# LayerNorm, causal attention and a quantized FFN on eight cores: prologue order, residual placement and the slots of the side work

**Trace summary.** One profiled execution on the slowest core, in us unless ns is written; L12 is line 12 of the kernel. 1 busy time (PEld: TensorE's weight loads), 2 busy tenths in 40 slices (PEclk: granted clock), 3 DMA queues, 4 the chain that ended last, 5 costly groups with the idle time before them and its releaser, 6 DMA issues.

```text
span 1911.8 us, 31661 instructions; the slowest of 8 cores (1904.5 to 1911.8 us)
## 1 busy us (share of the span) xinstructions
PE 1725.6 (90%) x8028; PEld 781.7 (41%) x8028; DVE 1328.1 (69%) x1833; ACT 897.5 (47%) x1391; POOL 1062.1 (56%) x853
## 2 busy tenths in 40 slices
PE   4597879888999977999999888888999899999998
PEld 1243334334444433444444333333444444444444
DVE  7487877787766777777777556555666586666665
ACT  2144465555555444344444466676544233333333
POOL 3362555666545466555555356666655465555556
PEclk9799989999999999999999999999999899999999
DMA  6345534445432432113321523333311754222222
GB/s 174 99 128 172 170 127 152 133 149 159 148 134 91 157 108 94 56 45 103 100 78 55 171 92 103 98 107 103 105 45 44 244 165 147 94 94 89 78 83 89
DMA packets 110669, 219.03 MB, mean 115 GB/s; under 512 B 13984, under 2 KB 21152, under 8 KB 110496
## 3 DMA queue, kind: packets, MB, share of 16 engines
q1 hardware_dynamic: 110496, 217.01, 35.0%
HBM read 153.00 MB, written 63.96 MB: 113 GB/s over the span
## 4 chain that ended last, share of the span: by engine, by line
PE 70%; ACT 8%; issue 7%; DVE 6%; DMA 4%; POOL 2%; SPq 2%; DVEq 0%; ACTq 0%; POOLq 0%
PE PB L597 10%; PE PB L606 9%; PE PB L598 9%; PE PB L608 9%; PE PB L703 9%; PE PB L653 7%; PE PB L666 7%; PE PB L684 6%; PE PB L533 4%; DMA XT<-xT 2%; DVE COL L1064 2%; DVE YP L1073 1%; ACT L852 1%; ACT TMP L808 1%; ACT SIN L852 1%
## 5 line engine op out<-in xcount | busy, mean ns | idle before, releaser
L1278 POOL TENSOR_TENSOR ACC<-ACC,TMP 128x512 f32<-128x512 f32 x496 | 637.8, 1289 | 506.7 <-ACT TMP L808 505.6
L1073 DVE SCALAR_TENSOR_TENSOR YP<-PB,CST,YP 128x512 f32<-128x512 f32 x896 | 669.9, 748 | 288.5 <-PE PB L598 168.2
L808 ACT ACTIVATE TMP<-PB,CST 128x512 f32<-128x512 f32 x496 | 336.4, 684 | 651.9 <-PE PB L608 643.7
L1090 DVE SCALAR_TENSOR_TENSOR ACC<-PB,CST,ACC 128x512 f32<-128x512 f32 x496 | 370.0, 746 | 170.2 <-PE PB L608 157.2
L597 PE MATMUL PB<-H,Q 128*128 128x512 bf16 x1024 | 391.6, 382 | 66.7 <-ACT TMP L808 41.7
L606 PE MATMUL PB<-Y,Q 128*128 128x512 bf16 x1024 | 393.2, 384 | 63.8 <-DVE YP L1073 45.2
L608 PE MATMUL PB<-Y,Q 128*128 128x512 bf16 x1024 | 393.6, 384 | 0.0
L598 PE MATMUL PB<-H,Q 128*128 128x512 bf16 x1024 | 391.7, 383 | 0.0
L666 PE MATMUL PB<-XC,BT 128*128 128x512 bf16 (+3 forms) x960 | 265.2, 353 | 0.0
L703 PE MATMUL PB<-PP,VT 128*128 128x512 bf16 (+2 forms) x960 | 264.9, 349 | 0.0
L684 PE MATMUL PB<-WV,XC 128*128 128x512 bf16 x768 | 250.8, 384 | 0.0
(11 more groups left out here) (96 smaller groups left out, 1340.3 us busy)
## 6 DMA issues: line engine op xcount, KB each, us to landing
Q<-hq SPq DMA_DIRECT2D x192, 256.0 KB, 2.9
QST<-q SPq DMA_DIRECT2D x64, 512.0 KB, 5.2
hq<-Q SPq DMA_DIRECT2D x64, 256.0 KB, 2.1
XNAT<-x SPq DMA_DIRECT2D x16, 512.0 KB, 5.9
WST<-wqk SPq DMA_DIRECT2D x16, 512.0 KB, 6.0
XT<-xT SPq DMA_DIRECT2D x32, 256.0 KB, 4.7
hR<-XT SPq DMA_DIRECT2D x32, 256.0 KB, 2.1
HRR<-hR SPq DMA_DIRECT2D x32, 256.0 KB, 4.0
```

The source lines that it names most:

```text
L808: scalar.activation(TMP[u % 2][:], PB[ffn_bank(n)][:], AF.Identity, scale=sc).then_inc(a_f2, 1)
L1073: vector.scalar_tensor_tensor(YP[K % 2][:], PB[ffn_bank(n)][:], S1[:, k * 8 + g:k * 8 + g + 1], YP[K % 2][:], ALU.mult, ALU.add).then_inc( ...
L1090: vector.scalar_tensor_tensor(ACC[:, g, :], PB[ffn_bank(n)][:], sc, ACC[:, g, :], ALU.mult, ALU.add).then_inc(v_f2, 1)
L1278: gpsimd.tensor_tensor(ACC[:, g, :], ACC[:, g, :], TMP[u % 2][:], ALU.add).then_inc(g_acc, 1)
```

**Starting point.**

- time, median of 3: 1911.81 us (1910.78 to 1914.28)
- profiled execution: 1913.31 us, span 1911.8 us on core 5
- busy: PE 1725.6 us (90%), VectorE 1328.1 (69%), GpSimd 1062.1 (56%), ScalarE 897.5 (47%)
- granted TensorE clock, mean: 0.973 on core 5, 0.970 to 0.976 over the cores
- DMA: 219.03 MB, mean 115 GB/s
- chain that ended last: PE 70%, ACT 8%, issue 7%, DVE 6%, DMA 4%

**Computes.**

```python
xn = layernorm(x)                        # x: (8, 2048, 1024) f32
# attention on xn; the softmax is over the whole causal score matrix of a batch row
q, k, v = xn @ Wq + bq, xn @ Wk + bk, xn @ Wv + bv
s = where(causal, q @ k.T / 32, -1e30)
e = exp(s - s.max(all)); att = (e / e.sum(all)) @ v
# FFN on xn, weights are int32 codes with one scale per 128 rows and column
h = layernorm(xn) * gamma + beta
y = silu(h @ dequant(fc1_q) + fc1_bias)  # 1024 -> 4096
z = y @ dequant(fc2_q) + fc2_bias        # 4096 -> 1024
# layernorm of the FFN's residual path included, the returned sum is
x = x + att + (xn + 0.5 * z)
```

**Change tried.** In the prologue the row statistics are finished before the weights, their three matmuls are placed after pieces 1 to 3 and their copies on ScalarE after pieces 2 to 4, the staging buffers of the weights go from 4 to 8, and the loads of xT follow all weight loads. The residual is no longer summed by VectorE: the normalised chunk is stored in its place, and in the last stage x and xn are both loaded and added on GpSimd. `between` gives VectorE's side operations slots of their own, one after every fourth slot (or every second when one is late); ScalarE's exponentials, their copies, the silu and the weight conversions get slots apart from each other. The ring of fc2 temporaries (TMP) goes from 2 to 4. The core of the diff:

```diff
-    PROD[_p] = (0, 6 + 17 * _r, gend("R", 1, 2) + 4 + 23 * _r, gend("R", 0, 2) + 4 + 14 * _r)[_q]
-
-EXP0 = gend("X", 0, 0) + 4
-EXPSTEP = 16
+    PROD[_p] = (0, 4 + 20 * _r, gend("R", 1, 2) + 4 + 25 * _r, gend("R", 0, 2) + 4 + 14 * _r)[_q]
+
+EXP0 = (gend("X", 0, 0) + 12) // 16 * 16 + 8.5
 WV0 = gend("B", 0, 7) + 6
 
 
 def exp_at(m):
-    return EXP0 + EXPSTEP * (m // 2) + 0.2 * (m % 2)
+    return EXP0 + 16 * (m // 2) + 0.2 * (m % 2)
+
+
+def between(wanted):
+
+    at = {}
+    pos = 0
+    for t, name, i in sorted(wanted, key=lambda e: e[0]):
+        free = max(-(-t // 4) * 4, pos + 4)
+        pos = free if free - t < 10 else pos + 2
+        at[name, i] = pos + 0.5
+    return at
...
-                act.append((n + 2.5, "silu", K))
-                pool.append((n + 4, "yl", K))
+                t = n + (2.5 if k >= NF - 2 else 6.5)
+                act.append((t, "silu", K))
+                pool.append((t + 2.7, "yl", K))
...
-                act.append((t + 3.2, "cq1", K))
-                sp.append((t + 6, "q1st", K))
+                late = 10.5 if k >= 3 else 3.2
+                act.append((t + late, "cq1", K))
+                sp.append((t + late + 2.5, "q1st", K))
...
-        sp.append((t - 4, "xtld", p))
-        dve.append((t, "xu", p))
-        dve.append((t + 0.2, "xn", p))
-        act.append((t + 1.5, "xh", p))
-        pool.append((t + 1.5, "hs", p))
-        pool.append((t + 2.5, "xl", p))
-        dve.append((t + 1.5, "res", p))
-        dve.append((t + 1.7, "col", p))
-        sp.append((t + 3, "resst", p))
-        act.append((t + 4, "hh", p))
-        pool.append((t + 6, "hl", p))
-        sp.append((t + 8, "hst", p))
...
+        extra += [(t, "xu", p), (t + 0.1, "xn", p), (t + 0.2, "col", p)]
     for q, (kind, a, b) in enumerate(GROUPS):
-        t = GEND[q] + 1
+        t = GEND[q] + 2
+        if kind == "R":
+            if b == 0 and a < 2:
+                extra.append((max(GEND[q - 1] - 7, PROD[15] + 10 if a == 1 else 513), "dg", a))
+        elif kind == "B":
+            extra.append((t + 2, "blo", (a, b)))
+        elif kind == "S":
+            extra.append((t + 3, "smax", (a, b)))
+        elif kind == "V":
+            extra.append((t, "vadd", (a, b)))
+        elif kind == "O":
+            extra.append((t - 1, "oev", a * ND + b))
+    for u in range(8, 16):
+        sp.append((4 + 8 * (u - 8), "xnat", u))
+        extra.append((20 + 8 * (u - 8), "bn", u))
+    for kt in range(ND):
+        t = WV0 + 20 * kt
+        sp.append((max(WV0, t - 30), "wvld", kt))
+        for h in range(2):
+            act.append((t + 4 * h + 2, "wvh", (kt, h)))
+            extra.append((t + 4 * h + 5, "wvl", (kt, h)))
+    at = between(extra)
+    for (name, i), t in at.items():
+        dve.append((t, name, i))
+
+    for p, t in PROD.items():
+        sp.append((t - 5, "xtld", p))
+        t = at["xn", p]
+        act.append((t + 2, "xh", p))
+        pool.append((t + 2, "hs", p))
+        sp.append((t + 1.5, "xnst", p))
+        pool.append((t + 4.5, "xl", p))
+        t = max(t + 8, at["col", p] + 1.5)
+        act.append((t, "hh", p))
+        pool.append((t + 2.5, "hl", p))
+        sp.append((t + 5, "hst", p))
...
-            dve.append((t + 0.8, "blo", (a, b)))
...
-            dve.append((t, "oev", u))
-            sp.append((GEND[q - 1] - 4, "hrld", u))
+            ld = GEND[q - 1] - (8 if a == 0 else 12)
+            sp.append((ld, "hrld", u))
+            pool.append((ld + 6, "hx", u))
             if a == 0:
-                t0 = max(t, SLOT2[3 * NF, b] + 1) + 3
+                t0 = max(at["oev", u], SLOT2[3 * NF, b] + 1) + 3
                 (dve if b % 2 == 0 else pool).append((t0, "o0add", b))
             else:
-                sp.append((GEND[q - 1] - 4, "hfld", u))
-                pool.append((GEND[q - 1] + 2, "ht", u))
-                sp.append((t + 2, "ost", u))
-    for u in range(8, 16):
-        sp.append((4 + 8 * (u - 8), "xnat", u))
-        dve.append((20 + 8 * (u - 8), "bn", u))
+                sp.append((ld + 0.2, "hfld", u))
+                pool.append((ld + 8, "ht", u))
+                sp.append((at["oev", u] + 1.5, "ost", u))
...
         act.append((t, "exp", m))
-        act.append((t + 0.5, "ph", m))
-        pool.append((t + 2, "plo", m))
-        sp.append((t + 5, "pst", m))
+        t += 4.3 if m % 2 == 0 else 9.3
+        act.append((t, "ph", m))
+        pool.append((t + 1.5, "plo", m))
+        sp.append((t + 4, "pst", m))
...
-    WST = [sb(f"WST{i}", R_AT[4] + 4096 * i, [128, D], F32) for i in range(4)]
+    WST = [sb(f"WST{i}", (R_AT[4] if i < 4 else MW_AT) + 4096 * i, [128, D], F32) for i in range(8)]
...
-    TMP = [sb(f"TMP{i}", TMP_AT + 2048 * i, [128, CW], F32) for i in range(2)]
...
+    TMP += [small(f"TMP{i}", [128, CW]) for i in (2, 3)]
+    HXR = [small(f"HXR{i}", [128, CW]) for i in range(2)]
...
-            if 4 <= ec < 7:
-                w.wait_ge(a_row, ec - 4)
-                row(3, ec - 4, PB[7]).then_inc(p_row, 1)
+            if 1 <= ec < 4:
+                w.wait_ge(a_row, ec - 1)
+                row(3, ec - 1, PB[7]).then_inc(p_row, 1)
...
-                w.wait_ge(g_acc, u - 1)
+                w.wait_ge(g_acc, u - 3)
                 w.wait_ge(p_f, n + 1)
-                scalar.activation(TMP[u % 2][:], PB[ffn_bank(n)][:], AF.Identity, scale=sc).then_inc(a_f2, 1)
+                scalar.activation(TMP[u % 4][:], PB[ffn_bank(n)][:], AF.Identity, scale=sc).then_inc(a_f2, 1)
...
+        sqrt(0)
+        sqrt(1)
         for ec in range(ND):
             w_hi(ec)
-            if ec < 2:
-                sqrt(ec)
-            if 4 <= ec < 7:
-                rowev(3, ec - 4)
+            if 2 <= ec < 5:
+                rowev(3, ec - 2)
...
-        def res(p):
-            c = 3 - p // ND
-            w.wait_ge(v_xn, p + 1)
-            vector.tensor_tensor(XT[c][p % ND][:], XT[c][p % ND][:], XN[c][p % 2][:],
-                                 ALU.add).then_inc(v_res, 1)
...
+        stats_b(0)
+        stats_c(0)
+        dg(3)
         for ec in range(ND):
             w_lo(ec)
-            if ec == 0:
-                stats_b(0)
-            if ec == 1:
-                stats_c(0)
-                dg(3)
-            if ec >= 6:
-                xu(ec - 6)
-                xn(ec - 6)
-                res(ec - 6)
+        for p in range(2):
+            xu(p)
+            xn(p)
...
+        def hx(u):
+            w.wait_ge(d_hr[u % 2], 32 * (u // 2 + 1))
+            gpsimd.tensor_tensor(HRR[u % 2][:], HRR[u % 2][:], HXR[u % 2][:], ALU.add).then_inc(g_hx, 1)
...
-                if ec >= 2:
-                    w.wait_ge((a_wq, a_wk)[b], ec - 1)
+                i = (2 * ec + b) % 8
+                if ec >= 4:
+                    w.wait_ge((a_wq, a_wk)[b], ec - 3)
                     if b == 1:
-                        w.wait_ge(g_wk, ec - 1)
+                        w.wait_ge(g_wk, ec - 3)
                     elif ec % 2 == 0:
-                        w.wait_ge(v_wq, ec // 2)
+                        w.wait_ge(v_wq, ec // 2 - 1)
                     else:
-                        w.wait_ge(g_wq, ec // 2)
-                    w.wait_ge(v_ac, 2 * (ec - 1))
+                        w.wait_ge(g_wq, ec // 2 - 1)
+                    w.wait_ge(v_ac, 2 * (ec - 3))
...
-        def resst(p):
+        def xnst(p):
             c, dt = 3 - p // ND, p % ND
-            w.wait_ge(v_res, p + 1)
+            w.wait_ge(v_xn, p + 1)
             w.wait_ge(d_res[p % 2], 16 * (p // 2))
-            sync.dma_start(out=hR_h[c, dt], in_=XT[c][p % ND][:]).then_inc(d_res[p % 2], 16)
+            sync.dma_start(out=hX_h[c, dt], in_=XN[c][p % 2][:]).then_inc(d_res[p % 2], 16)
...
-            sync.dma_start(out=HRR[u % 2][:], in_=hR_h[c, dt]).then_inc(d_hr[u % 2], 16)
+            sync.dma_start(out=HRR[u % 2][:], in_=xT_h[dt, :, c * CW:c * CW + CW]).then_inc(d_hr[u % 2], 16)
+            w.wait_ge(g_hx, u - 1)
+            sync.dma_start(out=HXR[u % 2][:], in_=hX_h[c, dt]).then_inc(d_hr[u % 2], 16)
...
-            if ec >= 3:
-                xtld(ec - 3)
-        xtld(5)
-        xtld(6)
-        xtld(7)
+        for p in range(ND):
+            xtld(p)
         q32(0, 0)
         q32(0, 1)
-        resst(0)
-        resst(1)
+        xnat(4)
+        xnat(5)
         q32(1, 0)
         q32(1, 1)
-        xnat(4)
-        xnat(5)
-        for p in range(2, ND):
-            resst(p)
+        for p in range(ND):
+            xnst(p)
```

More of the change, by code:

```diff
@@ L205, in timetable @@
     for p, t in PROD.items():
-        sp.append((t - 4, "xtld", p))
-        dve.append((t, "xu", p))
-        dve.append((t + 0.2, "xn", p))
-        act.append((t + 1.5, "xh", p))
-        pool.append((t + 1.5, "hs", p))
-        pool.append((t + 2.5, "xl", p))
-        dve.append((t + 1.5, "res", p))
-        dve.append((t + 1.7, "col", p))
-        sp.append((t + 3, "resst", p))
-        act.append((t + 4, "hh", p))
-        pool.append((t + 6, "hl", p))
```

(95 more changed lines are left out.)

50 lines of the change are left out of this document (24 added, 26 removed).

**After the run.** New time over old: 0.9309, so faster.

The changed kernel takes 0.9309 of the time before (95% interval 0.9282 to 0.9336): its undisturbed runs took 1778.81 and 1781.32 us, some 132 us less than 1911.81. That is outside the forecast range, on the faster side.

What follows compares the result with a forecast made beforehand. The prediction took TensorE, busy 90% of the span, as the bound. Its terms 27 + 25 + 23 + 5 = 80 us gave 1912 - 80 = 1832 us, stated as 1835 us with possible added costs, range 1790 to 1885 us.

Steps and rivals of the forecast that it cites:

- The prologue: Before the FFN slots: rows leave the ring, staging buffers double, weight product ends near 67 us, 33 us earlier; counted 27 us.
- The exponentials: At 1200 to 1300 us: spreading two exponentials and two copies on ScalarE saves 25 of 41.7 us of TMP eviction waits.
- VectorE's side work in gaps: First 800 us: one side operation per gap removes about half of 45.2 us YP waits, 23 us, plus 5 us clock.
- The last stage: Added GpSimd sums and second loads in the last stage may cost a few microseconds.
- the forecast's way to the other side: Later side work and doubled residual loads hold up the load queue and in-order engines: 1922 us; chance of slower 0.10.

**Why the prediction was right in its direction and too small.**

The main cause of the gain, 132 us by the slowest cores, is that the engines which empty TensorE's banks no longer fall behind in the FFN slots: in slots 0 to 768 TensorE's waits fell from 74.4 to 13.3 us, in slots 1024 to 1400 from 35.0 us to none, and its clock rose with it. On core 3, of which all that follows speaks where no other is named, slots 0 to 768 became 84 us shorter and slots 1024 to 1400 47 us; the prologue gave 13 (17 on the median core), and the start of the last stage took 20 back. The forecast was 80 us, less a few, in a range whose fast end, 1790 us, was 9 to 11 us too slow: 27 in the prologue, 25 at the exponentials, 28 in the first 768 slots with the clock.

**The prologue, forecast 27 us.** Right in kind, too large. The first half of the weight product ended at 80 us and not near 67. Most of that is the start: TensorE started at 30.6 us, where it had started at 20.3 and the forecast had 20 to 25. VectorE now builds the row statistics first, and it does so while GpSimd splits weights; its products that take 0.69 us at the median took 2.6 us there, twice, and the first split on VectorE 3.14 us where its fastest takes 1.22. These three are 5.8 us above the times named, an estimate of what the overlap cost; no run takes it apart. Once begun, TensorE needed 50 us, where the forecast had 42 to 47: waits for splits fell from 27.2 to 5.4 us, but ScalarE's copy of a row stayed in the chain at 43 us, and the granted clock was 0.66 from 64 to 72 us. The second half took 3 us longer, where I had allowed 6, so that was not the error.

**The exponentials, forecast 25 us of the waits on ScalarE's evictions.** The stretch and the wait were right; the cause was seen in part, and the size was too small. I took two exponentials and two copies in a row for the burst that delays evictions. Put back together in the changed kernel, they cost 2 us. Moving silu alone, four slots later in the kernel before, took these slots from 334.3 to 288.5 us. Before, silu with its table load stood right ahead of the burst, with only the one fc1 tile between them that ScalarE evicts in a step: 6.9 us of ScalarE without an eviction of an fc2 tile, and 18 of TensorE's 19 waits on these evictions end behind such a row. With silu moved, the longest row left there is 4.9 us, and the 32.0 us of these waits are gone. So the gain came through a part of the change that the forecast had not priced; that the named stretch gained as it did was luck. The 12 us above the waits are clock, granted at 0.98 over this stretch before and at 1.00 after, which the forecast counted in the first 768 slots alone. That the exponentials' spacing would have been enough with silu in its old place was not run.

**VectorE's side work in gaps, forecast 23 us and 5 of clock in the first 768 slots.** This is the step that failed most. TensorE's waits on YP, the tile in which VectorE sums the fc1 tiles of a step, named VectorE as the engine that came last, and I priced only the one part of the change that is about VectorE's places, and those waits alone, at half. That part was sized about right: taking the gaps out of the changed kernel cost 16 to 23 us. But TensorE's waits fell by 61 us and not 23, and its clock, 0.97 before and 0.99 after, gave 23 us and not 5, a term for which the forecast showed no working. The rest came from parts that I had left at zero. Done in turn from before to changed, the 84 us are: 24 for the residual sums off VectorE (706 to 682 us), 23 for ScalarE's scaling of a chunk behind GpSimd's work and not in front of it (to 660), 8 for the wider step between chunks, the halved weight conversions and four temporaries (to 651, not separated, but with the other parts in place two temporaries were as fast as four), 20 for ScalarE's order of silu and conversions (to 632, read on core 5), and 9 for VectorE's gaps and the longer leads between the engines' handoffs together (to 622). These steps depend on the order in which they are taken: silu alone, from before, gave 10.

**The last stage, forecast a few microseconds of loss.** Right in sign, too small: slots 1400 to 1600 took 20 us longer (12 to 20 over the cores). The loads of the residual were put 8 to 12 slots ahead and wait for their two buffers at the head of the one DMA queue, with the FFN's weight loads behind them; issuing them 4 slots ahead, as before, took back 8 and 12 us on the two cores that can be compared. Where the other half comes from stays open. This was the forecast's way to the other side; it was real, and a sixth of the gain.

ScalarE's table load takes 1.28 us here; it starts 0.01 us after the eviction ahead of it has ended, and silu starts 0.02 us after the load. The Trainium skill, ScalarE: Activation LUTs, section What ACT_TABLE_LOAD costs, gives about 1283 ns for the load and about 1380 ns of drain besides for a switch. The trace agrees with the first figure and shows no time for the second.

**What to carry to other kernels.**

Where every engine works through one list in order, what counts is how much stands in a row ahead of an eviction, not how busy the engine is: with slots 1024 to 1400 ScalarE was busy 213 us before and 214 us after, and the stretch went from 334 to 288 us. So add up all that an engine does between two evictions, whatever part of the program it belongs to; the row here was 6.9 us, and the exponentials with their copies and table load only 3.8 of it. An operation that waits for another engine counts with its wait: in the kernel before without the residual sums, ScalarE stood 43.9 us of the first 768 slots in front of scalings whose input GpSimd had not made; with these scalings four slots later it stood 8.4 us, and the stretch was 23 us shorter. And price every moved operation of such a list that waits for another engine, above all those in the middle of the queue, or keep the range open on that side.

**What the runs showed of the hardware.**

VectorE and GpSimd slowed each other in the prologue of the changed kernel. Its timeline:

```profile
21.50 5.75 DVE L1037 TENSOR_TENSOR ROWS<-CST,MR 128x512 f32<-128x512 f32 x3
21.67 5.03 POOL L1271 TENSOR_TENSOR WKT<-WST,WKT 128x1024 bf16<-128x1024 f32 x2 [20.97 <-ACT WKT L764]
...
27.17 3.14 DVE L1044 TENSOR_TENSOR WQT<-WST,WQT 128x1024 bf16<-128x1024 f32 x1
```

The three products of line 1037 take 5.75 us beside GpSimd's subtractions; the twelve executions of that line take 0.69 us at the median and 2.61 us at the longest, and line 1044 takes 1.22 us at its fastest. GpSimd's first three subtractions of line 1271 take 2.50, 2.57 and 3.10 us beside VectorE's work, and the one at 45.73 us, where VectorE does nothing, 2.12 us. Not every overlap costs: at 575.46 us one of the twelve products runs beside a GpSimd subtraction (line 1298) for all of its 0.69 us. The Trainium skill, GPSIMD Engine Reference, section 1. Specifications, says that the two engines share their interfaces to SBUF, with contention for VectorE's instructions that have two inputs there. The lines above agree with that, and the product at 575.46 us shows no contention.
